# Cross-attention and feed-forward on one core: the first feed-forward tiles' steps placed between the last attention steps

## The chip, the cores and the metric

The kernel runs on one core of a Trainium2 chip. The time is the device time of one execution in microseconds (us); the median of three runs before the change is 1123.33 us (1121.52 to 1124.31). Five engines work from queues of their own, in order: TensorE (PE; its weight loads are listed as PEld), VectorE (DVE), ScalarE (ACT), GpSimd (POOL) and SyncE (SP), which issues all DMAs. They wait for each other by semaphores alone.

## The reference

x is (32, 100, 512), the context (32, 361, 512), both fp32. There are 16 query heads in 4 groups of key and value heads, 32 wide.

```
a   = layernorm(x)
Q   = a @ Wq / sqrt(32);  K = ctx @ Wk;  V = ctx @ Wv          (K, V shared by 4 heads)
w   = softmax(Q K^T + slope[head] * (key - query), masked)
x1  = x + (w V) @ Wo
z   = layernorm(x1)
h   = silu(bit(z, w_gate)) * bit(z, w_up)                      (512 -> 2048)
h   = rms_norm(h) * ln_weight
out = x1 + bit(h, w_down)                                      (2048 -> 512)
bit(x, w): x rounded to 8 bits by its row's largest value, w to -1, 0, 1 by its mean size
```

## The kernel before

Everything is written out by hand: each engine has one function with its instructions in order, and `wait_ge(semaphore, count)` (`after` is the same, left out for counts of 0 or less) says what it waits for. There is no planner.

**Stages.** After the weights are made ternary and the queries projected, `slot(b)` on each engine handles a batch b of attention, B = 32 batches in all. A slot works on several batches at once: it projects keys and values of b + 1, makes the scores of b by query (`scores_by_query`, L557; eight steps, two halves of four), takes their maxima on VectorE (`maxima`, L1302), and makes the scores of b - 1 by key (`scores_by_key`, L581; two halves of three tiles), whose exponentials ScalarE puts into `probs` (`exponentials`, L885). POOL adds the three key tiles of `probs` (`add_probs`, L1058 and L1062). PE multiplies `probs` with V (`weigh_values`, L594) and the sums with ones (`denominators`, L606). VectorE makes reciprocals (`invert`, L1311, four per batch) and the normalised output in `attn_t` (`normalise_out`, L1318). So PE runs `slot` for B + 2 values and VectorE for B + 3, the last ones with little in them.

A score product by query waits for the maximum before it, since both use banks 0 and 1; a score product by key waits for the exponential before it, in banks 2 and 3. `put_shift` (L893) writes the maxima into the queries that the products by key read.

**Feed-forward.** The 3200 tokens are NTT = 25 tiles of 128. `project_out` (L673) multiplies `attn_t`, split into a high and a low part (`at_hi` on ScalarE, L948; `at_lo` on POOL, L1129), with Wo, split too (`wo_hi` on ScalarE, L938; `wo_lo` on VectorE, L1356). `add_residual` (L1369) gives x1, POOL the deviation (`f_deviation`), ScalarE the normalised `xm_sb` (`normal_tile`, L955), VectorE its scales (`scale_x`, L1382) and rounding (`quantise_x`, L1395, L1399), PE and ScalarE its transpose (`transpose_quantised`, L684; `save_xq`, L963). Then `gate` and `up` (L690) are made in quarters of 512, with `silus` (L972), `gate_hidden` (L1411), `weigh_hidden` on POOL (L1108, it reads `lnw_sb`), the rounding of the hidden row and `down` (L733). `tile(i)` on each engine holds these steps for tile i and those that run ahead: `project_out(i + 2)`, `scale_x(i + 1)`, `split_attn(i + 3)`.

**The join.** PE, ScalarE, POOL and VectorE (in `add_residual(0)`) wait for `norm_done` to reach B, the last batch normalised, ahead of their part of the feed-forward; SP waits for it ahead of the loads of the x tiles and of `lnw_sb`. Wo is loaded ahead of that wait, into `wo_raw`, a part of `h_sb`. The feed-forward buffers lie over those of attention: memory is taken from the same place after attention's are given back.

Eight PSUM banks of 512 fp32 columns are shared by both stages: attention has scores by query in 0 and 1, by key in 2 and 3, the output in 4, the denominators in 5, and 6 and 7 for the rest. The feed-forward:

```
GATE_AT = (6, 5, 0, 7)
UP_AT = (2, 4, 5, 2)
WO_AT, XT_AT, HT_AT, DOWN_AT = 1, 6, (3, 5), 3
```

Of the kernel before, what the change touches and what calls it, by code (L numbers as in the profile page):

```python
# [11 lines left out]
F32 = mybir.dt.float32  # L12
# [53 lines left out]
def xattn_ffn(nc, x, ctx, mask, wq, wk, wv, wo, w_gate, w_up, w_down, ln_w,  # L66
# [25 lines left out]
    with ExitStack() as whole:  # L92
# [107 lines left out]
        h_sb = ffn("h_sb", [P, 2, F], F32)  # L200
        wo_raw = h_sb[:, 0, :].rearrange("p (c n) -> p c n", n=D)
# [3 lines left out]
        lnw_sb = ffn("lnw_sb", [P, F], F32)  # L205
        x1_sb = ffn("x1_sb", [P, 4, D], F32)
# [4 lines left out]
        silu_sb = ffn("silu_sb", [P, 2, 512], F32)  # L211
        hw_sb = ffn("hw_sb", [P, F], F32)
        h_round = ffn("h_round", [P, F], F32)
        hq_sb = ffn("hq_sb", [P, F], BF16)
        hq_t = ffn("hq_t", [P, FB, P], BF16)
        sq_sb = ffn("sq_sb", [P, F], BF16)
        out_sb = ffn("out_sb", [P, 2, D], F32)
# [3 lines left out]

        sc = ffn("sc", [P, 4, 12], F32)
        AMAX, CLIP, INV, QX, GSC, USC, MS, HCLIP, HINV, QH, DSC, SPARE = range(12)
        sums = ffn("sums", [P, 4, 4], F32)
        late.close()
# [6 lines left out]
        den_bank = banks[:, 5, :]  # L232

# [25 lines left out]
        def exps_before(b, h, t):  # L259
            return 2 * NT * b + NT * h + t  # L260

# [5 lines left out]
        def _(sp):  # L267
# [128 lines left out]
            sp.wait_ge(s["norm_done"], B)  # L396
# [10 lines left out]
            load_tile(1)  # L407
            sp.dma_start(lnw_sb[:], ln_w.rearrange("(o f) -> o f", o=1).broadcast_to([P, F])
# [11 lines left out]
        def _(pe):  # L420
# [179 lines left out]
            def denominators(b):  # L600
# [4 lines left out]
                for g in range(GROUPS):  # L605
                    last = nc.tensor.matmul(den_bank[DH * g:DH * (g + 1), 0:QCOL], ones[0:TILE_N[0], 0:DH],  # L606
                                            psum2[0:TILE_N[0], g * QCOL:(g + 1) * QCOL], start=True, stop=True)
# [47 lines left out]
            for b in range(B + 2):  # L655
                slot(b)


            pe.wait_ge(s["norm_done"], B)
# [34 lines left out]
            def gate(i, q):  # L694
                if not 0 <= i < NTT:
                    return
                if q == 0:
# [7 lines left out]
            def up(i, q):  # L705
                if not 0 <= i < NTT:
                    return
                if q == 2:
# [29 lines left out]
            def tile(i):  # L738
                gate(i, 0)
                gate(i, 1)  # L740
                up(i, 0)
# [12 lines left out]
            for i in range(-2, NTT + 1):  # L754
                tile(i)
# [3 lines left out]
        def _(act):  # L759
# [145 lines left out]
            def slot(b):  # L905
# [6 lines left out]
                save_keys(b + 1)  # L912
                exponentials(b - 1, 1, 0)
                save_out(b - 2)
                exponentials(b - 1, 1, 1)
# [16 lines left out]
            for b in range(B + 2):  # L932
                slot(b)


            act.wait_ge(s["f_wo_in"], 16 * GROUPS)
            for c in range(HPG):
                nc.scalar.copy(wo_hi[:, c, :], wo_raw[:, c, :]).then_inc(s["f_woh"], 1)  # L938
            act.wait_ge(s["norm_done"], B)
# [4 lines left out]
            def split_attn(i):  # L944
                if not 0 <= i < NTT:
                    return
                after(act, s["f_wo"], i - 1)
# [68 lines left out]
            for i in range(-3, NTT + 1):  # L1016
# [4 lines left out]
        def _(pool):  # L1021
# [32 lines left out]
            def add_probs(b, h):  # L1054
# [4 lines left out]
                                        probs[0:TILE_N[0], 1, part], ALU.add).then_inc(s["psum_half"], 1)  # L1059
                pool.wait_ge(s["exp_saved"], exps_before(b, h, NT))  # L1060
# [4 lines left out]
            for b in range(B):  # L1065
                add_probs(b, 0)
                add_probs(b, 1)


            pool.wait_ge(s["norm_done"], B)  # L1070
            pool.wait_ge(s["f_step"], 4)
# [52 lines left out]
            def low_attn(i):  # L1124
                if not 0 <= i < NTT:
                    return
                pool.wait_ge(s["f_ath"], i + 1)
# [15 lines left out]
            for i in range(-3, NTT + 1):  # L1143
                if i == 0:
                    pool.wait_ge(s["f_lnw_in"], 16)
# [4 lines left out]
        def _(dve):  # L1150
# [154 lines left out]
            def invert(b, n):  # L1305
# [5 lines left out]
                nc.vector.reciprocal(rden[:, n, :], den_bank[:, n * S:(n + 1) * S]).then_inc(s["inv_ok"], 1)  # L1311
# [10 lines left out]
            def slot(b):  # L1322
# [7 lines left out]
                maxima(b, 0, 3)  # L1330
# [199 lines left out]
```

## Time and profile before

| what | value |
|---|---|
| median of three runs | 1123.33 us |
| profiled execution | 1124.21 us, its span 1122.4 us |
| TensorE busy | 996.9 us, 89% |
| VectorE busy | 849.1 us, 76% |
| ScalarE busy | 742.6 us, 66% |
| GpSimd busy | 527.3 us, 47% |
| mean granted TensorE clock | 0.948 of 2.4 GHz |

Times of the trace count from the start of the span. A row of a timeline merges like instructions that follow each other ("x4"); in brackets stands how long the engine sat idle before it and who released it. A window's clock is a share of TensorE's full clock. Attention's slots fill the time until about 737 us, the feed-forward the rest from about 742 us. In the profile `x1_sb` is shown as `x_sb` and `psum2` as `psum`.

### The profile page before, as it was taken

What the parts mean: (1) busy time and instruction counts of PE and PEld (TensorE: products, weight loads), DVE (VectorE), ACT (ScalarE), POOL (GpSimd) and SP (SyncE); (2) the same over time, 40 slices, a digit from 0 to 9 for tenths busy, and PEclk for the clock granted to TensorE, in tenths of its full rate; (3) what the DMA queues carried; (4) which work ended last, traced back from release to release, by engine and by line L of the source; (5) the groups of instructions that cost most, each with busy time, mean ns of one, the idle gap of its engine ahead of it and who ended that gap; (6) DMA issues with size and microseconds to landing.
All of it is one profiled execution on the core that took longest, in us unless ns stands there. A gap on an engine that the chain in (4) does not pass through costs nothing.

```text
span 1122.4 us, 17898 instructions
## 1 busy us (share of the span) xinstructions
PE 996.9 (89%) x6001; PEld 685.3 (61%) x6038; DVE 849.1 (76%) x1396; ACT 742.6 (66%) x1292; POOL 527.3 (47%) x635
## 2 busy tenths in 40 slices
PE   2654987879999999999999999758999999999997
PEld 2542987767667777677776777324555555555553
DVE  3547655357888888888888888657999999999996
ACT  3656544347777777777776776626777777777775
POOL 0003222014554445544455544446777666666763
PEclk9656998989999999999999999868999999999999
DMA  8922466865555555555555554310111111111100
GB/s 315 272 88 74 160 230 238 289 205 166 172 159 166 171 171 166 162 169 165 178 159 171 169 160 119 79 65 11 38 39 38 38 38 39 38 38 39 39 29 29
DMA packets 75865, 142.82 MB, mean 127 GB/s; under 512 B 7486, under 2 KB 34878, under 8 KB 75614
## 3 DMA queue, kind: packets, MB, share of 16 engines
q1 hardware_dynamic: 75774, 141.68, 39.9%
q8 instruction: 49, 0.80, 0.3%
q14 instruction: 42, 0.34, 0.1%
HBM read 95.12 MB, written 47.55 MB: 127 GB/s over the span
## 4 chain that ended last, share of the span: by engine, by line
PE 74%; DMA 6%; issue 5%; DVE 5%; SPq 4%; ACT 4%; POOL 2%; POOLq 0%; ACTq 0%; DVEq 0%
PE banks L690 15%; PE banks L518 10%; PE banks L557 9%; PE banks L733 7%; PE banks L594 7%; PE banks L581 6%; PE banks L673 6%; PE banks L511 4%; DMA x_sb<-in_x_dram 4%; PE banks L606 2%; PE banks L478 2%; PE banks L724 2%; PE banks L545 1%; ACT v_t L866 1%; PE banks L436 1%
## 5 line engine op out<-in xcount | busy, mean ns | idle before, releaser
L1302 DVE TENSOR_REDUCE neg_max<-banks 100x2 f32<-100x724 f32 x256 | 234.0, 914 | 102.7 <-PE banks L557 99.5
L1058 POOL TENSOR_TENSOR psum<-probs 128x800 f32<-128x800 f32 x64 | 122.5, 1915 | 260.3 <-PE banks L606 229.6
L885 ACT ACTIVATE probs<-banks 128x800 f32<-128x800 f32 (+1 forms) x192 | 161.5, 841 | 72.9 <-PE banks L581 72.2
L1108 POOL TENSOR_TENSOR hw_sb<-h_sb,lnw_sb 128x512 f32<-128x512 f32 x100 | 141.4, 1436 | 42.1 <-DVE h_sb L1411 42.1
L557 PE MATMUL banks<-k_st,q_st 105*100 105x362 f32 x512 | 141.2, 357 | 9.5 <-DVE neg_max L1302 4.9
L1062 POOL TENSOR_TENSOR psum<-psum,probs 128x800 f32<-128x800 f32 x64 | 121.2, 1894 | 10.8 <-ACT probs L885 2.2
L557 PEld LDWEIGHTS banks<-k_st,q_st 105*100 105x100 f32 x512 | 73.1, 167 | 60.1 <-DVE neg_max L1302 32.2
L581 PE MATMUL banks<-q_st,k_st 105*128 105x400 f32 (+1 forms) x384 | 102.7, 349 | 3.9 <-ACT probs L885 3.9
L1311 DVE RECIPROCAL rden<-banks 128x100 f32<-128x100 f32 x128 | 97.9, 770 | 9.3 <-PE banks L606 9.3
L690 PE MATMUL banks<-gate_t,xq_t 128*128 128x512 bf16 x387 | 95.2, 384 | 2.4 <-ACT xq_t L963 1.8
L690 PE MATMUL banks<-up_t,xq_t 128*128 128x512 bf16 x389 | 96.6, 381 | 0.6
L1411 DVE SCALAR_TENSOR_TENSOR h_sb<-banks,sc,silu_sb 128x512 f32<-128x512 f32 x100 | 74.4, 750 | 25.3 <-PE banks L690 22.5
L733 PE MATMUL banks<-down_t,hq_t 128*128 128x512 bf16 x387 | 91.5, 379 | 1.5 <-ACT hq_t L998 0.8
L893 ACT ACTIVATE q_st<-banks,shift_pick 4x200 fp32r<-4x200 f32 x256 | 87.2, 409 | 2.6 <-PE banks L570 1.0
L1034 POOL TENSOR_TENSOR neg_mean<-moments,minus_one 100x1 f32<-100x1 f32 x32 | 10.8, 338 | 162.5 <-DVE moments L1236 91.9
L851 ACT CAST ctx_hi<-banks 128x362 fp32r<-128x362 f32 x128 | 58.9, 462 | 40.5 <-PE banks L511 39.6
L594 PE MATMUL banks<-probs,v_sb 128*32 128x400 f32 (+1 forms) x768 | 85.7, 521 | 0.0
L972 ACT ACTIVATE silu_sb<-banks,sc 128x512 f32<-128x512 f32 x100 | 67.9, 686 | 21.5 <-PE banks L690 18.9
L511 PE MATMUL banks<-ident,ctx_sb 128*128 128x128 f32 (+1 forms) x384 | 63.1, 274 | 12.9 <-ACT v_t L866 10.3
L581 PEld LDWEIGHTS banks<-q_st,k_st 105*128 105x128 f32 (+1 forms) x384 | 67.5, 185 | 7.4 <-ACT probs L885 3.7
L690 PEld LDWEIGHTS banks<-gate_t,xq_t 128*128 128x128 bf16 x400 | 39.3, 99 | 49.5 <-ACT xq_t L963 1.8
L511 PEld LDWEIGHTS banks<-ident,ctx_sb 128*128 128x128 f32 (+1 forms) x384 | 44.5, 140 | 40.5 <-issue 35.3
(153 smaller groups left out, 2231.2 us busy)
## 6 DMA issues: line engine op xcount, KB each, us to landing
q_st<-q_scratch SPq DMA_DIRECT2D x64, 328.1 KB, 3.3
k_st<-k_scratch SPq DMA_DIRECT2D x64, 297.0 KB, 3.6
ctx_sb<-in_ctx_dram SPq DMA_DIRECT2D x64, 256.0 KB, 2.9
q_scratch<-q_hi SPq DMA_DIRECT2D x16, 800.0 KB, 5.5
k_scratch<-k_hi SPq DMA_DIRECT2D x64, 181.0 KB, 2.8
ctx_sb<-in_ctx_dram SPq DMA_DIRECT2D x32, 210.0 KB, 3.5
x_sb<-in_x_dram SPq DMA_DIRECT2D x32, 200.0 KB
q_scratch<-q_lo SPq DMA_DIRECT2D x8, 800.0 KB, 8.6
```

Source lines behind the costliest of these rows:

```text
L511: last = nc.tensor.transpose(work(c + 1)[:, TILE_AT[t]:TILE_AT[t] + TILE_N[t]], ctx_sb[0:TILE_N[t], b % 2, t, c * P:(c + 1) * P], ident[0: ...
L518: last = nc.tensor.matmul(work(bank)[:, 0:KP], w[:, c, :], src[:, c, :], start=(c == 0 and w is hi and src is ctx_hi), stop=(c == DB - 1 a ...
L557: last = nc.tensor.matmul(sq_bank[0:S, g % 2, 0:KP], q_st[0:ROWS, b % 2, g, r * S:(r + 1) * S], k_st[0:ROWS, b % 2, g, :], start=True, sto ...
L581: last = nc.tensor.matmul(st_bank[0:TILE_N[t], g % 2, 0:QCOL], k_st[0:ROWS, b % 2, g, TILE_AT[t]:TILE_AT[t] + TILE_N[t]], q_st[0:ROWS, b % ...
L594: last = nc.tensor.matmul(o_bank[DH * g:DH * (g + 1), 0:QCOL], v_sb[0:TILE_N[t], b % 2, t, DH * g:DH * (g + 1)], probs[0:TILE_N[t], t, g * ...
L690: last = nc.tensor.matmul(banks[:, bank, :], xq_t[:, c, :], w[:, c, q * 512:(q + 1) * 512], start=(c == 0), stop=(c == DB - 1))
L733: last = nc.tensor.matmul(banks[:, DOWN_AT, :], hq_t[:, c, :], down_t[:, c, :], start=(c == 0), stop=(c == FB - 1))
L885: nc.scalar.activation(probs[0:k, t, 2 * h * QCOL:2 * (h + 1) * QCOL].rearrange("p (g q) -> p g q", g=2), st_bank[0:k, :, 0:QCOL], ACT.Exp ...
L1058: nc.gpsimd.tensor_tensor(psum2[0:TILE_N[0], part], probs[0:TILE_N[0], 0, part], probs[0:TILE_N[0], 1, part], ALU.add).then_inc(s["psum_ha ...
L1062: nc.gpsimd.tensor_tensor(psum2[0:TILE_N[0], part], psum2[0:TILE_N[0], part], probs[0:TILE_N[0], 2, part], ALU.add).then_inc(s["psum_ok"], 1)
L1108: nc.gpsimd.tensor_tensor(hw_sb[:, part], h_sb[:, i % 2, part], lnw_sb[:, part], ALU.mult).then_inc(s["f_hw"], 1)
L1302: nc.vector.tensor_reduce(neg_max[0:S, h, :, SHIFT_AT + r], sq_bank[0:S, :, 0:KP], AX_X, ALU.max, negate=True).then_inc(s["max_done"], 1)
```

## The change

The order of the feed-forward's first steps and attention's last ones is written as one on each engine. Wo is split inside slot 31; `at_hi` of tiles 0 and 1 too. The output projections of tiles 0 and 1 stand between the last score products by key; the denominators, reciprocals and product of the last batch stand inside tile 0, and these denominators get bank 7. The waits for all of `norm_done` become waits for the batches that a tile reads (`batches_of`) and waits for the banks that are taken over. The buffers are laid out anew, so that those that are written early do not lie over what the last batch still reads: `wo_raw` is now `x1_sb`. SP's load of `lnw_sb` waits for the last score product by key. Loops over slots up to B - 1 and tiles from 1 on keep their order. Context lines are mostly left out here:

```diff
@@ buffers and banks @@
-h_sb = ffn("h_sb", [P, 2, F], F32)
-wo_raw = h_sb[:, 0, :].rearrange("p (c n) -> p c n", n=D)
...
-lnw_sb = ffn("lnw_sb", [P, F], F32)
-x1_sb = ffn("x1_sb", [P, 4, D], F32)
...
-silu_sb = ffn("silu_sb", [P, 2, 512], F32)
-hw_sb = ffn("hw_sb", [P, F], F32)
-h_round = ffn("h_round", [P, F], F32)
-hq_sb = ffn("hq_sb", [P, F], BF16)
-hq_t = ffn("hq_t", [P, FB, P], BF16)
-sq_sb = ffn("sq_sb", [P, F], BF16)
-out_sb = ffn("out_sb", [P, 2, D], F32)
...
+lnw_sb = ffn("lnw_sb", [P, F], F32)
+h_round = ffn("h_round", [P, F], F32)
+sq_sb = ffn("sq_sb", [P, F], BF16)
+h_sb = ffn("h_sb", [P, 2, F], F32)
+hw_sb = ffn("hw_sb", [P, F], F32)
+gap = ffn("gap", [P, P + 8], F32)
+x1_sb = ffn("x1_sb", [P, 4, D], F32)
+wo_raw = x1_sb
+silu_sb = ffn("silu_sb", [P, 2, 512], F32)
+hq_sb = ffn("hq_sb", [P, F], BF16)
+hq_t = ffn("hq_t", [P, FB, P], BF16)
+out_sb = ffn("out_sb", [P, 2, D], F32)
...
+last_den_bank = banks[:, 7, :]
...
 def exps_before(b, h, t):
...
+def batches_of(i):
+    return min(B, (P * (i + 1) - 1) // S + 1)
+def den_home(b):
+    return last_den_bank if b == B - 1 else den_bank
...
 def steps_before(b, h, r):
...
@@ SyncE @@
-    sp.wait_ge(s["norm_done"], B)
...
     def load_tile(i):
...
+    sp.wait_ge(s["st_ready"], exps_before(B - 1, 1, NT))
...
@@ TensorE @@
-            last = nc.tensor.matmul(den_bank[DH * g:DH * (g + 1), 0:QCOL], ones[0:TILE_N[0], 0:DH],
+            last = nc.tensor.matmul(den_home(b)[DH * g:DH * (g + 1), 0:QCOL], ones[0:TILE_N[0], 0:DH],
...
-    for b in range(B + 2):
-        slot(b)
-    pe.wait_ge(s["norm_done"], B)
...
     def gate(i, q):
...
+        if i == 0:
+            if q == 1:
+                pe.wait_ge(s["inv_ok"], HPG * (B - 1))
+            elif q == 3:
+                pe.wait_ge(s["inv_ok"], HPG * B)
...
     def up(i, q):
...
+        if i == 0 and q == 0:
+            pe.wait_ge(s["exp_saved"], exps_before(B, 0, 0))
+        if i == 0 and q == 1:
+            pe.wait_ge(s["o_saved"], B)
...
     def tile(i):
...
+        if i == 0:
+            denominators(B - 1)
...
-    for i in range(-2, NTT + 1):
+    for b in range(B):
+        slot(b)
+    scores_by_key(B - 1, 0, 1)
+    transpose_shift(B - 1, 1)
+    project_out(0)
+    scores_by_key(B - 1, 0, 2)
+    denominators(B - 2)
+    scores_by_key(B - 1, 1, 0)
+    scores_by_key(B - 1, 1, 1)
+    project_out(1)
+    scores_by_key(B - 1, 1, 2)
+    for t in range(NT):
+        weigh_values(B - 1, t)
+    transpose_quantised(0)
+    for i in range(NTT + 1):
...
@@ ScalarE @@
+        if b == B - 1:
+            split_wo()
...
+        if b == B - 1:
+            split_attn(0)
+            split_attn(1)
...
-    for b in range(B + 2):
-        slot(b)
-    act.wait_ge(s["f_wo_in"], 16 * GROUPS)
-    for c in range(HPG):
-        nc.scalar.copy(wo_hi[:, c, :], wo_raw[:, c, :]).then_inc(s["f_woh"], 1)
-    act.wait_ge(s["norm_done"], B)
+    def split_wo():
+        act.wait_ge(s["f_wo_in"], 16 * GROUPS)
+        for c in range(HPG):
+            nc.scalar.copy(wo_hi[:, c, :], wo_raw[:, c, :]).then_inc(s["f_woh"], 1)
...
     def split_attn(i):
...
+        act.wait_ge(s["norm_done"], batches_of(i))
...
-    for i in range(-3, NTT + 1):
+    for b in range(B):
+        slot(b)
+    exponentials(B - 1, 0, 1)
+    put_shift(B - 1, 1)
+    exponentials(B - 1, 0, 2)
+    exponentials(B - 1, 1, 0)
+    save_out(B - 2)
+    exponentials(B - 1, 1, 1)
+    exponentials(B - 1, 1, 2)
+    normal_tile(0)
+    save_out(B - 1)
+    split_attn(2)
+    save_xq(0)
+    for i in range(NTT + 1):
...
@@ GpSimd @@
-    def add_probs(b, h):
+    def add_first(b, h):
...
+    def add_last(b, h):
+        part = slice(2 * h * QCOL, 2 * (h + 1) * QCOL)
...
-    for b in range(B):
-        add_probs(b, 0)
-        add_probs(b, 1)
-    pool.wait_ge(s["norm_done"], B)
-    pool.wait_ge(s["f_step"], 4)
+    def add_probs(b, h):
+        add_first(b, h)
+        add_last(b, h)
...
     def low_attn(i):
...
+        pool.wait_ge(s["norm_done"], batches_of(i))
...
-    for i in range(-3, NTT + 1):
-        if i == 0:
-            pool.wait_ge(s["f_lnw_in"], 16)
+    for b in range(B - 1):
+        add_probs(b, 0)
+        add_probs(b, 1)
+    pool.wait_ge(s["f_step"], 4)
+    low_attn(0)
+    low_attn(1)
+    add_first(B - 1, 0)
+    f_deviation(0)
+    add_last(B - 1, 0)
+    add_first(B - 1, 1)
+    product_scales(0)
+    add_last(B - 1, 1)
+    low_attn(2)
+    pool.wait_ge(s["f_lnw_in"], 16)
+    pool.wait_ge(s["den_ready"], B)
+    for i in range(NTT + 1):
...
@@ VectorE @@
-        nc.vector.reciprocal(rden[:, n, :], den_bank[:, n * S:(n + 1) * S]).then_inc(s["inv_ok"], 1)
+        nc.vector.reciprocal(rden[:, n, :], den_home(b)[:, n * S:(n + 1) * S]).then_inc(s["inv_ok"], 1)
...
     def normalise_out(b):
...
+        if b == B - 1:
+            scale_steps()
+            split_wo(0)
+            split_wo(1)
...
+        if b == B - 1:
+            split_wo(2)
+            split_wo(3)
...
-    for b in range(B + 3):
-        slot(b)
-    dve.wait_ge(s["f_step"], 3)
-    nc.vector.tensor_scalar(w_step[:], w_mean[:], 1.0 / QP, None, ALU.mult).then_inc(s["f_step"], 1)
-    dve.wait_ge(s["f_woh"], HPG)
-    for c in range(HPG):
+    def scale_steps():
+        dve.wait_ge(s["f_step"], 3)
+        nc.vector.tensor_scalar(w_step[:], w_mean[:], 1.0 / QP, None, ALU.mult).then_inc(s["f_step"], 1)
+    def split_wo(c):
+        dve.wait_ge(s["f_woh"], c + 1)
...
     def add_residual(i):
...
-        if i == 0:
-            dve.wait_ge(s["norm_done"], B)
...
+        if i == 0 and q == 0:
+            dve.wait_ge(s["pv_done"], NT * B)
+            dve.wait_ge(s["psum_ok"], 2 * B)
...
     def tile(i):
...
+        if i == 0:
+            for n in range(HPG):
+                invert(B - 1, n)
+            normalise_out(B - 1)
...
-    for i in range(-2, NTT + 1):
+    for b in range(B):
+        slot(b)
+    invert(B - 3, 3)
+    normalise_out(B - 3)
+    add_residual(0)
+    for n in range(HPG):
+        invert(B - 2, n)
+    scale_x(0)
+    quantise_x(0)
+    normalise_out(B - 2)
+    add_residual(1)
+    for i in range(NTT + 1):
...
```

## Rows read from the trace of the kernel before

**Rows 1.** Windows: stretch in us; busy us (instructions) by engine; PE clock, DMA share, GB/s.

```profile
700.00:720.00 20.00, 16.20 (x94) 8.71 (x94) 14.61 (x18) 12.06 (x24) 13.39 (x8) 0.93 0.47 119
...
740.00:760.00 20.00, 8.58 (x28) 6.17 (x28) 12.25 (x20) 2.66 (x5) 5.86 (x9) 0.67 0.27 92
...
1000.00:1100.00 100.00, 98.98 (x551) 54.70 (x561) 90.71 (x155) 75.41 (x105) 68.75 (x111) 1.00 0.11 35
```

**Rows 2.** Windows of 2 us in the join, same columns.

```profile
718.00:720.00 2.00, 2.00 (x10) 0.53 (x10) 0.54 (x1) 0.84 (x1) 1.86 (x2) 0.50 0.00 0
...
730.00:732.00 2.00, 1.07 (x7) 0.55 (x10) 1.97 (x4) 0.85 (x2) 1.86 (x2) 0.50 0.00 0
```

**Rows 3.** Chain of waits in order of time: start us, us, what.

```profile
712.87 0.81 PE banks L606 x8
...
742.25 4.54 DVE wo_lo L1356 x4
...
746.93 4.98 PE banks L673 x12
...
757.15 1.49 DVE x_round L1395
...
781.36 2.76 PE banks L673 x12
...
795.62 2.77 PE banks L673 x12
```

**Rows 4.** Timeline of TensorE: start us, us, line, output and inputs, shapes, count.

```profile
708.09 0.55 PE L557 MATMUL banks<-k_st,q_st 105*100 105x362 f32 x2
...
730.95 1.00 PE L581 MATMUL banks<-q_st,k_st 105*106 105x400 f32 x2 [0.93 <-ACT probs L885]
...
737.38 1.45 PE L606 MATMUL banks<-psum,ones 128*32 128x400 f32 x8 [2.18 <-POOL psum L1062]
...
759.15 0.61 PE L684 MATMUL banks<-ident_bf,xq_sb 128*128 128x128 bf16 x4 [3.28 <-DVE xq_sb L1399]
...
760.84 3.19 PE L690 MATMUL banks<-gate_t,xq_t 128*128 128x512 bf16 x7 [1.08 <-ACT xq_t L963]
...
773.84 1.90 PE L690 MATMUL banks<-gate_t,xq_t 128*128 128x512 bf16 x7 [0.68 <-ACT xq_t L963]
```

**Rows 5.** Timeline of ScalarE, same columns.

```profile
711.29 0.84 ACT L885 ACTIVATE probs<-banks 106x800 f32<-106x800 f32 x1
...
735.79 2.18 ACT L938 CAST wo_hi<-h_sb 128x512 fp32r<-128x512 f32 x4
...
742.21 1.14 ACT L948 CAST at_hi<-attn_t 128x512 fp32r<-128x512 f32 x2 [4.24 <-DVE attn_t L1318]
...
755.01 0.81 ACT L955 ACTIVATE xm_sb<-x_sb,frstd 128x512 f32<-128x512 f32 x1 [11.67 <-POOL frstd L1100]
```

**Rows 6.** Timeline of VectorE; the last row counts one line (ns min/median/max).

```profile
714.22 0.92 DVE L1302 TENSOR_REDUCE neg_max<-banks 100x2 f32<-100x724 f32 x1 [1.47 <-PE banks L557]
...
738.87 2.69 DVE L1311 RECIPROCAL rden<-banks 128x100 f32<-128x100 f32 x4 [5.30 <-PE banks L606]
...
768.86 1.61 DVE L1411 SCALAR_TENSOR_TENSOR h_sb<-banks,sc,silu_sb 128x512 f32<-128x512 f32 x2 [0.67 <-PE banks L690]
...
L1318 DVE TENSOR_TENSOR attn_t<-o_sb,rden x32: 564/568/1719, 278.3 to 741.6; 128x400 f32<-128x400 f32 x32
```

**Rows 7.** Timeline of GpSimd.

```profile
719.76 1.89 POOL L1062 TENSOR_TENSOR psum<-psum,probs 128x800 f32<-128x800 f32 x1
...
742.99 3.24 POOL L1129 TENSOR_TENSOR at_lo<-attn_t,at_hi 128x512 fp32r<-128x512 f32 x2 [5.67 <-ACT at_hi L948]
```

**Rows 8.** SyncE's timeline, then DMA issues: count, KB each, us to landing.

```profile
704.92 1.76 SPq L395 DMA_DIRECT2D h_sb<-in_L_xattn_Wo_dram  x4
...
h_sb<-in_L_xattn_Wo_dram SPq DMA_DIRECT2D x4, 256.0 KB, 6.9
...
lnw_sb<-in_L_ffn_ln_weight_dram SPq DMA_DIRECT2D x1, 1024.0 KB, 8.4
```

## The prediction

> **What bounds the kernel now.** Batches are numbered 0 to 31, token tiles 0 to 24, halves 0 and 1, quarters 0 to 3.
>
> I read the windows first [rows 1]. In the feed-forward stage TensorE is busy 98.98 of 100 us and VectorE 90.71, so TensorE sets the pace: the output projections on the chain start at 781.36 and 795.62 [rows 3], a tile takes 14.26 us. Between the stages TensorE is busy 16.20 us in 700 to 720 and 8.58 us in 740 to 760, at mean clocks of 0.93 and 0.67 [rows 1]. The finer windows [rows 2] tell why: at 718 to 720 and at 730 to 732 the granted clock is 0.50, which is 1.2 of 2.4 GHz. In the second TensorE is busy 1.07 of 2 us: attention's last batch has no projections to fill the gaps.
>
> The chain of waits [rows 3] gives the serial path of the join: denominators of batch 31, reciprocals and product on VectorE, wo_lo, the first output projection (4.98 us at the low clock, 2.76 us when warm), then normalising and rounding of tile 0, and the first gate product at 760.84. The second tile's gate product starts at 773.84 [rows 4]. From there nothing in the order of the work changes, and the kernel needs 348.6 us to the end of its span of 1122.4 us. So the question is only: at what time does the gate product of tile 1 start after the change?
>
> **The change part by part.** The loops before batch 31 keep their order on every engine, so I start at 708.09, where the first score product of slot 31 starts [rows 4].
>
> *Loads.* The four DMAs of Wo are issued at 704.92 to 706.68 and land a median of 6.9 us after issue [rows 8]; the last should land at 706.3 + 6.9 = 713.2. Until now nobody wanted them before 735.79 [rows 5]. The two x tiles go onto SP's queue right behind, where before they waited for the last norm_done, and are covered. lnw_sb takes 8.4 us to land [rows 8]. It is issued after the last score product by key, about 738, and lands about 746.5; the first hidden quarter can want it at about 751, so it costs nothing with 4 us of cover. Were the cover gone, it would cost the overshoot one for one.
>
> *Slot 31 on ScalarE.* The exponential at 711.29 ends at 712.14. Then ScalarE must wait for Wo until 713.2 and make four casts, 2.18 us [rows 5]: 715.4. Only then comes the next exponential, which before started within 1 us of the one at 711.29 ending. Behind it go o_sb and two at_hi casts, 1.14 us [rows 5], before the next exponential. Queued behind them is PE's score product by key, which needs the bank that the exponential empties.
>
> *Slot 31 on VectorE.* The maximum at 714.22 ends at 715.1 [rows 6]. Two wo_lo splits follow, 4.54/4 = 1.14 us each [rows 3], and w_step, a small operation: 717.5. A reciprocal, 2.69/4 = 0.67 us or a little more [rows 6], and the next maximum starts at 718.3. Without the splits it would start at 715.9. PE's next score product waits for each maximum, so this is 2.4 us of delay on the path. Three more rounds follow. With full-clock matmuls the maxima end at 719.2, 720.8 and 722.6 (0.9 of VectorE and 0.7 to 0.9 of TensorE each), two further splits take until 724.9, and the last maximum ends at 725.8. With the 0.50 clock in 717 to 723 the matmuls of these rounds take 1.8 more: 727.6. The idle of PE in this slot grows, so I take the later end, close to the low-clock windows of [rows 2]: with the transpose of the shift, the first output projection starts at 728.0. POOL's at_lo (3.24 us for two, [rows 7]) can start when its last addition of batch 30, which ends at 721.65 now [rows 7], has moved by some 2 us, and the first is done by 725.5: in time.
>
> *From there to the first gate product*, PE, ScalarE and VectorE are serial: output projection of tile 0, 2.8 [rows 3]; four score products by key (half 0 tile 2, then half 1) and the three exponentials between them [rows 5]: 4 x 0.5 + 3 x 0.85 = 4.55, the last of them after the second projection (a pair of these products takes 1.00 us at the low clock, [rows 4], so 0.5 at the full one); output projection of tile 1, 2.8; xm after the last exponential, 0.81 [rows 5]; from its end at 755.82 to x_round at 757.15, 1.33 [rows 3]; from there to the transposes at 759.15, 2.0 [rows 4]; and on to the gate product at 760.84, 1.7 [rows 4]. The sum is 2.8 + 4.55 + 2.8 + 0.81 + 1.33 + 2.0 + 1.7 = 16.0, and some six hand-overs of an estimated 0.1 in its first part add 0.6: 16.6. The denominators, the product with V, the reciprocals of batch 30 (2.69, [rows 6]) and POOL's additions (1.9 each, [rows 7]) lie beside it. Gate product of tile 0 at 744.6 if the clock is full. The bound from the other side has both projections at the low clock, 4.98 instead of 2.76 [rows 3], and the score products doubled: + 4.4 + 2.0, 751. Solid work brought the clock back in 740 to 760, whose mean is 0.67 [rows 1] although it was 0.50 at the projection's start, and two projections are solid work; I take a surcharge of 1.0: 745.6, which is 15.2 us earlier than 760.84.
>
> *Tile 0 grows.* Before, it took 13.0 us from gate to gate [rows 4]. Now the denominators of batch 31 stand between its products (0.81 us warm, [rows 3], to 1.45 at the low clock, [rows 4]), and VectorE makes four reciprocals, 2.69, and the product into attn_t, 0.57 to 1.72 [rows 6], between its second and third hidden quarter. Gate quarter 3 waits for those reciprocals, because the denominators lie in its bank. After them VectorE still has scale_x(1), two hidden quarters and the rounding of tile 1, on which the next gate product waits. VectorE had 0.67 us of slack there [rows 6]. So 0.81 + 2.69 + 0.57 - 0.67 = 3.4 at the least and 1.45 + 2.69 + 1.72 - 0.67 = 5.2 at the most; POOL is weighing the first quarters at that time, so I take 4.2. What was removed from the join is thus in part given back inside tile 0. Gate product of tile 1: 745.6 + 13.0 + 4.2 = 762.8, against 773.84: 11.0 us earlier.
>
> *The rest.* The new layout, the constant waits (norm_done by batch, f_woh by piece, den_ready) that are met long before in steady tiles, and the second home of the last denominators change no instruction of a steady tile: 0, with VectorE's idle, (100 - 90.71) x 0.1426 = 1.3 us a tile [rows 1], as cover. wo_raw now lies in x1_sb; its last reader ends by 727 and its first writer, the residual of tile 0, comes at 731.
>
> A rule that speaks against the splits' new place: the product into attn_t, which reads two SBUF tensors, takes 1.72 us while POOL adds and 0.57 us when POOL is idle [rows 6]. The Trainium skill, SBUF - State Buffer, section "SBUF: two separate sides", says that the port pair which VectorE and GpSimd share is an exclusive lock, held for a whole instruction. The trace agrees, with 1.72 against 0.57. By that rule each split in slot 31 can wait for the rest of a whole POOL addition; this is the second rival below.
>
> **Sum.** The profiled execution took 1124.21 us (span 1122.4), 0.9 above the median of 1123.33. Span after: 1122.4 - 11.0 = 1111.4; the median: 1123.33 - 11.0 = 1112.3.
>
> **The rivals.**
> *The clock stays low over the whole join.* For it: every stretch without projections fell to 0.50 [rows 2], and the new slot 31 has more idle time. Against: two projections are added just there. Then gate 0 at 751, tile 0 grows by 5.2: 751 + 18.2 = 769.2, 4.6 us earlier: 1118.7.
> *The splits are locked out.* Each of the four waits for the rest of a 1.9 us addition [rows 7]: 0.57 + up to 1.9 instead of 1.14, less where they follow each other; some 2.4 us in all. 1112.3 + 2.4 = 1114.7. For it: POOL makes its four additions of batch 30 in this slot, until 721.65 [rows 7], so one is under way at most times. Against: the mean of 1.14 already holds such waits.
> *All at full clock and 3.4 in tile 0*: projection at 726.2, gate 0 at 742.8, gate 1 at 759.2: 14.6 us earlier, 1108.7.
> *The tiles get longer (slower than before).* The mechanism: VectorE and POOL fall into another phase after the new start, so that in each tile two more of VectorE's operations meet a POOL operation, at 1.15 us each (1.72 - 0.57, [rows 6]). VectorE has about 1.3 us idle in 14.26; 2.3 us more makes it the bound and the period 15.2: 24 x 0.95 = 23 us, less 11: 1135. It decides from 1.8 us more a tile. Against: every tile from the third has the same phase, although the first two ran in another.
> *The change does not overlap anything*, because one in-order wait (f_wol or f_x1ok on PE) closes up the join: 1123.
>
> **How the numbers follow.** The forecast about 1112 has 0.53, the low clock 0.14, the lock-out 0.12, the full gain 0.14, longer tiles 0.04, no effect 0.03. The range 1106.8 to 1118.7 takes in the first four to their ends. About 0.3% (3.4 us) is what a measurement of this kernel can tell from no change. Faster by more than that (below 1120): 0.93; within: 0.03; slower: 0.04.
>
> **What would show it.** The gate product of tile 1 starts near 763; the period stays at 14.26. wo_hi is cast at 713 to 715.5 with a wait for a DMA ahead of it; two wo_lo splits stand at 715 to 718 and two ahead of the last maximum; L673 has a group near 728 and one near 735; in tile 0 the reciprocals stand ahead of gate quarter 3 with PE waiting for them, and that tile takes 17 us. Wrong, if the period of the steady tiles moves, if the slots before 31 do, or if PE waits for lnw_sb's product or for at_lo.

## The result, and the profile after

The changed kernel takes 1111.95 us in the median of four runs (1108.35 to 1113.37), the kernel before 1123.5 in the same comparison: a ratio of 0.9895, with the 95% interval 0.9866 to 0.9924. The forecast was 1112.3. A second comparison (below) gives 0.9914, 0.9892 to 0.9935. The profiled execution took 1113.2 us with a span of 1111.4, 11.0 us below the 1122.4 of before. The time was met to within half a microsecond, but not all of it where I had put it, as the rows tell.

Windows of the kernel after, columns as in [rows 1]:

```profile
700.00:720.00 20.00, 14.88 (x79) 7.34 (x79) 15.12 (x19) 13.28 (x27) 11.03 (x6) 0.75 0.49 126
720.00:740.00 20.00, 16.28 (x97) 8.75 (x90) 11.93 (x19) 8.66 (x15) 14.58 (x13) 0.91 0.18 66
740.00:760.00 20.00, 14.89 (x55) 6.61 (x56) 12.69 (x21) 8.02 (x12) 8.36 (x13) 0.74 0.06 15
1000.00:1100.00 100.00, 98.81 (x558) 52.98 (x555) 88.86 (x152) 75.15 (x104) 66.60 (x109) 1.00 0.10 33
```

TensorE is now busy 14.88, 16.28 and 14.89 us in the three stretches of the join, where the kernel before had 16.20 in 700 to 720 and 8.58 in 740 to 760 [rows 1]. The steady stage is as before: TensorE 98.81 of 100 us, and tile 1 takes 14.27 us from gate product to gate product.

Timeline of TensorE after: the first score product of slot 31, the gate products of tile 0 (first and last quarter) and of tile 1.

```profile
705.11 0.55 PE L564 MATMUL banks<-k_st,q_st 105*100 105x362 f32 x2
...
743.14 3.60 PE L692 MATMUL banks<-gate_t,xq_t 128*128 128x512 bf16 x8 [0.68 <-ACT xq_t L993]
...
753.29 1.04 PE L692 MATMUL banks<-gate_t,xq_t 128*128 128x512 bf16 x4 [2.58 <-DVE rden L1367]
...
761.42 0.82 PE L692 MATMUL banks<-gate_t,xq_t 128*128 128x512 bf16 x3 [0.68 <-ACT xq_t L993]
```

These answer [rows 4]. Slot 31 starts at 705.11 instead of 708.09, tile 1's gate product at 761.42 instead of 773.84. I call the time between the two the join: 65.75 us before, 56.31 after, 9.4 less. The other 1.6 us of the 11.0 are not the join's: 3.0 lie ahead of slot 31, and 1.4 come back after tile 1's start, which the kernel before needed 348.6 us to finish from and this one 350.0. The last row of TensorE shows why. The same sixteen products of tile 24's `down`, before and then after:

```profile
1115.54 3.63 PE L733 MATMUL banks<-down_t,hq_t 128*128 128x512 bf16 x16
```

```profile
1103.11 5.08 PE L744 MATMUL banks<-down_t,hq_t 128*128 128x512 bf16 x16
```

They took 5.08 us instead of 3.63; the granted clock was 0.50 in 1104 to 1106 of the second trace.

Chain of waits of the kernel after, in order of time, the pieces that carry the argument:

```profile
713.18 2.90 DVE wo_lo L1417 x2
...
725.80 2.80 PE banks L675 x12
...
732.15 2.75 PE banks L675 x12
...
738.31 2.10 DVE x_round L1455
...
740.43 1.38 DVE xq_sb L1459
...
750.56 2.69 DVE rden L1367 x4
...
753.29 4.16 PE banks L692 x12
```

The two wo_lo splits are on the chain, then both projections at full speed (2.8 us; 4.98 in [rows 3]), then x_round and xq, 3.5 us where [rows 3] and [rows 4] gave 2.0, and at 750.56 the reciprocals of batch 31, for which TensorE waits.

### The profile page after: what moved, and what is told of

Read it like the earlier page. It is cut to its first block, busy times and chain, and to the rows that moved or that the text cites. A ratio compares the mean times of both kernels' runs of the same rounds, so it can differ in the third digit from the quotient of the medians.

```text
span 1111.4 us, 17960 instructions
## 1 busy us (share of the span) xinstructions
PE 997.2 (90%) x6038; PEld 683.2 (61%) x6038; DVE 847.7 (76%) x1396; ACT 741.9 (67%) x1292; POOL 528.2 (48%) x635
## 4 chain that ended last, share of the span: by engine, by line
PE 76%; DMA 6%; issue 4%; SPq 4%; ACT 4%; DVE 4%; POOL 0%; ACTq 0%; DVEq 0%
PE banks L692 16%; PE banks L525 10%; PE banks L564 9%; PE banks L744 8%; PE banks L601 7%; PE banks L588 6%; PE banks L675 6%; PE banks L518 4%; DMA x_sb<-in_x_dram 3%; PE banks L613 2%; PE banks L485 2%; PE banks L735 2%; PE banks L552 1%; ACT v_t L893 1%; DMA attn_t<-in_L_ffn_w_down_dram 1%
## 5 line engine op out<-in xcount | busy, mean ns | idle before, releaser
L692 PE MATMUL banks<-up_t,xq_t 128*128 128x512 bf16 x400 | 99.8, 383 | 0.0
L744 PE MATMUL banks<-down_t,hq_t 128*128 128x512 bf16 x400 | 95.8, 383 | 0.6 <-ACT hq_t L1028 0.5
```

The lines of the kernel that those rows point to most:

```text
L692: last = nc.tensor.matmul(banks[:, bank, :], xq_t[:, c, :], w[:, c, q * 512:(q + 1) * 512], start=(c == 0), stop=(c == DB - 1))
L744: last = nc.tensor.matmul(banks[:, DOWN_AT, :], hq_t[:, c, :], down_t[:, c, :], start=(c == 0), stop=(c == FB - 1))
```

## The experiments

The columns of the table are read from the traces: start of slot 31 (the first of its eight score products by query); the time from there to the first output projection and to tile 0's gate product; tile 0, from its gate product to tile 1's; the join, which is the sum of the two before; the rest up to the end of the span. Some groups of eight gate products show only seven records with 0.22 or 0.40 us more idle ahead of them, [rows 4]'s at 760.84 among them: their first record is missing, so a mark can be up to 0.4 us late, and smaller differences in a column say nothing.

| kernel | slot 31 starts | to projection | to gate 0 | tile 0 | join | rest |
|---|---|---|---|---|---|---|
| before | 708.09 | 38.84 | 52.75 | 13.00 | 65.75 | 348.6 |
| before, again | 708.45 | 38.31 | 51.59 | 12.70 | 64.29 | 348.6 |
| layout_only | 704.37 | 37.87 | 52.28 | 13.48 | 65.76 | 348.6 |
| splits_only | 707.58 | 38.00 | 52.35 | 13.26 | 65.61 | 348.5 |
| after | 705.11 | 20.47 | 38.03 | 18.28 | 56.31 | 350.0 |
| after, again | 703.14 | 20.45 | 38.42 | 17.73 | 56.15 | 348.3 |
| split_late | 707.69 | 17.35 | 36.83 | 18.16 | 54.99 | 349.8 |
| den_early | 708.01 | 19.48 | 37.24 | 12.33 | 49.57 | 350.2 |
| den_pool | 706.11 | 20.46 | 35.81 | 11.45 | 47.26 | 348.5 |
| den_pool, again | 709.09 | 19.61 | 35.11 | 12.29 | 47.40 | 350.2 |
| den_pool_warm | 709.45 | 19.40 | 34.95 | 11.30 | 46.25 | 350.2 |
| both_pool | 708.56 | 17.29 | 34.22 | 12.70 | 46.92 | 348.5 |
| both_fill | 708.35 | 18.85 | 35.76 | 11.44 | 47.20 | 348.6 |

**The changed kernel again.** No edit.

> The changed kernel, unchanged, for a second trace. Question: of the 11.0 us between the two traces, 3.0 lie ahead of the last attention slot (it starts at 705.11 against 708.09) and -1.4 behind tile 1's gate product, while the join itself gives 9.4 (65.75 us before, 56.31 after, from the slot's first score product to tile 1's first gate product). Theory A: the 3.0 and the 1.4 are spread of the setup stage and of TensorE's clock in the tail, unrelated to the change; then the join is again 56.3 within 1.5 us, while the slot's start lies anywhere in 703 to 709. Rival B: the new layout moves the early stages too; then the start is again at 705 within 0.5. Time by both about 1112.

Measured: 1112.69 us, ratio 0.9914 (0.9892 to 0.9935). The join is 56.15 against 56.31, the slot starts 2 us earlier still, and the rest is 348.3. In all thirteen traces the start lies between 703.14 and 709.45 in kernels that do the same work up to there, and with the new layout alone it covers that whole range. So the 3.0 and the 1.4 are within the spread; what the spread of the setup stage hangs on stays open.

**Only the splits.** Projections and all that follows stand again behind the last batch:

```diff
             scores_by_key(B - 1, 1, 2)
             for t in range(NT):
                 weigh_values(B - 1, t)
+            denominators(B - 1)
+            pe.wait_ge(s["norm_done"], B)
+            project_out(0)
+            project_out(1)
             transpose_quantised(0)
```

(with VectorE, ScalarE and GpSimd in the same order)

> Of the change only this stays: the new layout, the loads ahead, and Wo and at_hi/at_lo split inside the last slot. Output projections, residual and normalising of tile 0 stand again behind the last batch's norm_done, and the last batch's denominators, reciprocals and product stand ahead of them. Theory A (the gain comes from the overlap of the projections and of tile 0's normalising with the last exponentials; the splits in the slot cost about as much as they save): the splits take 4.5 us of wo_lo off the chain and delay the slot by about 4, so the time is 1120 to 1125. Rival B (the gain comes from the splits being off the chain): 1114 to 1118.

Measured: 1121.91 us, ratio 1.0005 (0.9988 to 1.0022), join 65.61. Theory A. Taking the splits of Wo off the chain gained nothing by itself: slot 31 gives it back, its last score product by query starts 17.3 us into the slot instead of 13.6. The gain of the join comes with laying the projections and tile 0's normalising beside the last exponentials. The early splits are what lets the projections stand there, since they read both parts of Wo; the overlap without them was not run.

**Only the layout.** The kernel before with the new list of buffers.

> The kernel before with the new layout of the feed-forward buffers and nothing else (wo_raw in x1_sb, the gap). Theory A (where a buffer lies costs nothing): 1121 to 1124, join 65 to 66 us, a steady tile 14.26 us. Rival B (the new places ease or load a port, and part of the gain is theirs): 1 us or more off, visible in the steady tile's period.

Measured: 1124.44 us, ratio 1.0011 (0.9997 to 1.0026); join 65.76, as the 65.75 of the kernel before; tile 1 takes 14.26. Theory A: where the buffers lie costs nothing that can be measured.

**The kernel before, again.** No edit.

> The kernel before, for a second trace. Nine other traces put the start of the last slot anywhere from 703.1 to 709.5, in kernels that are alike up to there. If that is spread and not the change, this one falls in the same band, and the join is again 64 to 66 us (65.75, 64.2 with the new layout, 65.6 with only the splits moved).

Measured: 1123.06 us in one run; slot at 708.45, join 64.29. (The 64.2 that the expectation gives the new layout was counted from the slot's second score product; it is 65.76.) The join before is thus 64.3 to 65.75, after 56.2 to 56.3: 8.0 to 9.6 us.

**Denominators and reciprocals ahead of tile 0.**

```diff
                 weigh_values(B - 1, t)
+            denominators(B - 1)
             transpose_quantised(0)
...
             add_residual(1)
+            for n in range(HPG):
+                invert(B - 1, n)
+            normalise_out(B - 1)
             for i in range(NTT + 1):
```

(and both taken out of `tile`)

> The changed kernel with one move: denominators of batch 31 ahead of tile 0's transpose, where PE idles 4.4 us, and its four reciprocals and product ahead of tile 0's hidden quarters, where VectorE idles 5.2 us, instead of inside tile 0. Theory A (tile 0's growth from 13.0 to 18.3 us is the reciprocals standing between its quarters, with PE waiting 2.6 us for them and the low clock that this idle brings): gate 0 to gate 1 falls to 13.0 to 14.5, the time by 4 to 5 us: about 1107.5. Rival B (the growth is the low clock of the stage, whatever the order): tile 0 stays above 16.5 and the time at 1110 to 1112.

Measured: 1108.56 us, ratio 0.9876 (0.9859 to 0.9892) beside 0.9914 of the changed kernel on the same chip. Timeline of TensorE, then a row of the chain of waits:

```profile
742.08 0.88 PE L613 MATMUL banks<-psum,ones 128*32 128x400 f32 x8 [2.75 <-POOL psum L1107]
743.77 0.40 PE L686 MATMUL banks<-ident_bf,xq_sb 128*128 128x128 bf16 x4 [0.82 <-DVE xq_sb L1458]
...
745.25 8.18 PE banks L692 x31
```

The denominators at 742.08 wait for GpSimd's addition, in time TensorE has to spare; the products of tile 0 (31 of its 32 are on record) then run as one piece, 8.18 us, with no wait for a reciprocal. Tile 0 takes 12.33, a little below the 13.0 to 14.5 expected, although the clock was 0.53 in 746 to 748 here too. The join is 49.57, 6.6 to 6.7 less, and the time 4.1 less than the changed kernel's 1112.69, inside the 4 to 5 expected. Theory A.

**The splits later in slot 31.** ScalarE's casts behind `put_shift(31, 0)`, VectorE's wo_lo two behind the maximum of half 1 step 1 and two behind the last:

```diff
                 maxima(b, 0, 3)
-                if b == B - 1:
-                    scale_steps()
-                    split_wo(0)
-                    split_wo(1)
                 invert(b - 2, 0)
                 maxima(b, 1, 0)
                 invert(b - 2, 1)
                 maxima(b, 1, 1)
+                if b == B - 1:
+                    scale_steps()
+                    split_wo(0)
+                    split_wo(1)
```

> The changed kernel with the splits moved inside slot 31: ScalarE's casts of Wo behind put_shift (no wait for the load of Wo), at_hi behind the next exponential, VectorE's first two wo_lo behind the maximum of half 1 step 1 and the last two behind the last maximum. Theory A (the splits ahead of a maximum and an exponential are on the path and cost the slot: projection of tile 0 starts 20.5 us after the slot's first product, against 17.5 without them): it starts at 17.5 to 18.5 and the time falls by 2 to 3 us, to 1109 to 1110. Rival B (the path runs through the last exponentials and POOL's at_lo, the slot's delay has slack behind it): no more than 0.7 us, 1111 to 1112.

Measured: 1114.49 us, ratio 0.9936 (0.9921 to 0.995): not faster than the changed kernel, and both theories' times missed. The place was right, the projection starts after 17.35 us instead of 20.5. But look at it in the chain of waits, and at two windows before and in it:

```profile
725.34 4.23 PE banks L675 x12
...
733.11 2.76 PE banks L675 x12
```

```profile
722.00:724.00 2.00, 2.00 (x11) 0.26 (x10) 1.41 (x2) 0.00 (x0) 2.00 (x3) 0.50 0.00 0
726.00:728.00 2.00, 2.00 (x6) 1.57 (x5) 0.60 (x2) 1.27 (x4) 0.00 (x0) 0.50 0.00 0
```

The first projection takes 4.23 us, the second 2.76; the granted clock was 0.50 from 722 on. So 1.4 of the 3.1 us that the projection started earlier went to the clock. The join is 1.2 to 1.3 shorter; the time does not show it, since slot 31 starts 2.6 to 4.6 us later than in the changed kernel's two traces and the tail has the low clock. Whether the later start is chance in this kernel too, its four runs can't tell.

**GpSimd out of the way of the rounding.** den_early, and:

```diff
             add_first(B - 1, 1)
+            add_last(B - 1, 1)
             product_scales(0)
-            add_last(B - 1, 1)
-            low_attn(2)
             pool.wait_ge(s["f_lnw_in"], 16)
             pool.wait_ge(s["den_ready"], B)
+            low_attn(2)
```

> den_early, and on GpSimd the last addition of batch 31 stands ahead of product_scales(0), at_lo of tile 2 behind the wait for the denominators. In the traces of the changed kernel, of its repeat and of den_early, x_round and xq of tile 0 take 2.1 + 1.4 us while GpSimd makes that addition and at_lo; alone they take 0.5 and 0.4. Theory A (they wait for each other, so moving GpSimd's work off them gives the time back): x_round + xq at 2.0 or less, join (first score product of the last slot to tile 1's first gate product) 49.6 - 1.5 = 48 us, time about 1.5 below den_early. Rival B (something else hides it: the denominators or the transpose become late): join 49 to 50, no change. What of den_early came from the order inside tile 0 stays: den_early joined in 49.6 against 56.3 and 56.2 of the changed kernel.

Measured: 1104.29 us, ratio 0.9843 (0.982 to 0.9866), join 47.26. VectorE's timeline, then GpSimd's:

```profile
739.29 0.74 DVE L1454 TENSOR_SCALAR x_round<-xm_sb,sc 128x512 f32<-128x512 f32 x1
740.07 0.43 DVE L1458 TENSOR_SCALAR xq_sb<-x_round 128x512 bf16<-128x512 f32 x1
```

```profile
737.88 1.88 POOL L1107 TENSOR_TENSOR psum<-psum,probs 128x800 f32<-128x800 f32 x1
...
741.14 1.26 POOL L1171 TENSOR_TENSOR at_lo<-attn_t,at_hi 128x512 fp32r<-128x512 f32 x1 [0.91 <-DMA lnw_sb<-in_L_ffn_ln_weight_dram]
```

x_round and xq take 0.74 + 0.43 instead of 2.09 + 1.37: x_round starts in the last 0.5 us of GpSimd's addition, xq runs in the gap before at_lo. The join got 2.3 shorter than den_early's; 0.9 of that is tile 0 (11.45 against 12.33), which ran at another clock. Theory A. The chain of waits now takes another way:

```profile
730.94 1.88 POOL psum L1100
...
733.97 1.91 POOL psum L1107
735.88 1.87 POOL psum L1100
...
737.88 1.89 POOL psum L1107
...
739.81 0.88 PE banks L613 x8
```

From 730.94 on it runs through GpSimd's four additions of batch 31 and the denominators that need them, no longer through VectorE's rounding: TensorE's transposes stand behind the denominators in its order. VectorE's xq is done at 740.50 and the denominators end at 740.69, so of what comes sooner on VectorE alone nothing more can be gained here.

**Filling products ahead of tile 0.**

```diff
+            for n in range(8):
+                nc.tensor.matmul(banks[:, 0, :], down_t[:, n, 0:P], gate_t[:, 0, 0:512], start=True, stop=True)
             denominators(B - 1)
             transpose_quantised(0)
```

> den_pool, and PE makes eight more bf16 matmuls of 128x512 (1.7 us, into bank 0, their result is never read) in its idle time between the last product with V and the last denominators. Theory A (the low clock at tile 0's first products comes from that idle stretch, and costs about 1.7 us there): the granted clock stays 1.0 through tile 0's first products, 8 of them take 1.9 instead of 3.6 us, and the join is 1 to 2 us shorter than den_pool's. Rival B (VectorE and ScalarE bound tile 0 anyway, with the table load and four reciprocals between): clock up, but the join the same within 0.5 us. Rival C (the clock falls all the same, as 1.7 us of work is too little).

Measured: 1107.14 us, ratio 0.985 (0.9826 to 0.9874), join 46.25. It decides nothing: in the trace of den_pool the clock was at 1.00 in tile 0 without them, so of Theory A this pair says nothing. The second trace of den_pool did fall to 0.50 there (last section), that of both_fill, without these eight products, did not; whether they hold the clock stays open.

**Both orders together.** den_pool with split_late's order in slot 31.

> den_pool with split_late's order inside slot 31. In split_late the projection of tile 0 started 17.35 us after the slot's first product instead of 20.5, as forecast, but it took 4.23 instead of 2.8 us, at a clock of 0.50, and the join got only 1.2 us shorter (54.99 against 56.2); its time, 1114.5, was not lower than the changed kernel's 1112 to 1112.7, with a head that was 2.6 to 4.6 us later than in the two traces of the changed kernel. Theory A (the time of split_late was the head's spread; the join counts): join 46 to 47.5 and the time 1 below den_pool. Rival B (split_late's order costs something that the join does not show): the time 1 to 3 above den_pool.

Measured: 1105.28 us, ratio 0.9846 (0.9824 to 0.9869). Projection after 17.29 us, but 4.30 long, and the join 46.92, 0.3 to 0.5 less than den_pool's two. Neither theory's time is told apart from den_pool's.

**Filling products in slot 31.** Three such groups, of four, four and six, behind the score products of half 0 step 3 and half 1 step 0 and behind the first product with V.

> both_pool with fourteen filling bf16 matmuls (128x512, 0.22 us each, into bank 7, never read) in PE's idle gaps of slot 31. In both_pool the clock fell to 0.50 at about 722 and the projection of tile 0 took 4.30 instead of 2.8 us, products before it 1.5 more. Theory A (the idle gaps of the slot bring the low clock, and it takes back half of what the later splits gave): the clock stays at 1.0, tile 0's projection takes 2.8, the join 44 to 45 against 46.9. Rival B (the filling matmuls delay the slot by as much, since the gaps are short and PE is in order): projection 2.8, but it starts 1 to 2 us later, join 46 to 47. Rival C: the clock falls all the same.

Measured: 1105.27 us, ratio 0.9852 (0.982 to 0.9884), join 47.20, 0.3 more than both_pool's. A window of both_pool, then three of both_fill, then two rows of both_fill's chain:

```profile
724.00:726.00 2.00, 2.00 (x13) 1.10 (x6) 2.00 (x4) 0.15 (x1) 2.00 (x2) 0.50 0.00 0
```

```profile
724.00:726.00 2.00, 1.22 (x12) 0.55 (x4) 2.00 (x3) 0.89 (x2) 2.00 (x2) 1.00 0.00 0
726.00:728.00 2.00, 0.80 (x3) 0.68 (x4) 2.00 (x3) 1.30 (x4) 0.51 (x1) 0.91 0.00 0
728.00:730.00 2.00, 2.00 (x7) 1.52 (x6) 0.96 (x2) 0.00 (x0) 0.00 (x0) 0.50 0.00 0
```

```profile
724.54 2.53 DVE wo_lo L1424 x2
...
727.20 4.58 PE banks L683 x12
```

The clock holds at 1.00 where it had fallen in both_pool and split_late, so the filling products kept it up there, as far as one trace of each can tell. But the last maximum stands 0.5 us later in the slot than in both_pool, and the last two wo_lo behind it take 2.53 us instead of 1.28: GpSimd's at_lo is under way. TensorE waits 2 us for them, the clock falls behind that wait (0.91, then 0.50), and the projection takes 4.58. It starts 18.85 us into the slot instead of 17.29. None of the three theories is met: Theory A's clock holds but not its projection and join; the delay of Rival B is there (1.6 us), at a projection that is not 2.8; the clock falls as in Rival C, only later. The join would be longer still, had tile 0 not run at the full clock (11.44 against 12.70).

**den_pool again.** No edit.

> den_pool once more, for the best version: by the traces it is the head's spread that parts den_pool, its filled form and both_pool. Expected join 46.5 to 48, time 1104 to 1106, some 0.984 of before.

Measured: 1106.01 us, ratio 0.9853 (0.9828 to 0.9879), join 47.40. This is the version to keep. By the ratios to the kernel before it is 0.4 to 0.7% below the changed kernel, and it adds no work; the later splits (both_pool) and the products ahead of tile 0 (den_pool_warm) win 0.3 to 1.2 us of join that no time shows, the fills in slot 31 none.

## Why the prediction was right, and where it was not

*The chain picture and the flat steady stage*: right. Period 14.27, layout nothing, loads covered (GpSimd, VectorE and TensorE never waited for lnw_sb in the changed kernel; it landed 4.7 us after its issue, where I had 8.4). One sign that I had named for being wrong did come up, slot 31's start moved by 3.0 us, but the repeats put that within the spread of identical code.

*Wo's landing and the casts*: right. Times from the slot's start: casts expected at 5.1, seen at 5.4; the exponential behind them at 7.3, seen at 7.45. ScalarE's timeline:

```profile
710.48 2.18 ACT L967 CAST wo_hi<-x_sb 128x512 fp32r<-128x512 f32 x4 [1.34 <-DMA x_sb<-in_L_xattn_Wo_dram]
712.56 0.83 ACT L912 ACTIVATE probs<-banks 128x800 f32<-128x800 f32 x1
```

*VectorE in slot 31*: the mechanism right, terms off both ways. Expected 19.9 us to the projection, measured 20.5. The maximum behind the first two splits was expected 10.2 us into the slot and came at 11.6; from there it took 8.9 us where I had 9.7. Two wo_lo took 2.99 us, not 2.28, while GpSimd added; a second pair took 1.28, and there GpSimd's two at_lo took 4.08 where [rows 7] has 3.24: the other side waited. VectorE's timeline, then GpSimd's:

```profile
713.10 2.99 DVE L1417 TENSOR_TENSOR wo_lo<-x_sb,wo_hi 128x512 fp32r<-128x512 f32 x2
...
722.40 1.28 DVE L1417 TENSOR_TENSOR wo_lo<-x_sb,wo_hi 128x512 fp32r<-128x512 f32 x2
```

```profile
713.30 2.23 POOL L1108 TENSOR_TENSOR psum<-psum,probs 128x800 f32<-128x800 f32 x1
715.62 2.19 POOL L1101 TENSOR_TENSOR psum<-probs 128x800 f32<-128x800 f32 x1
...
721.98 4.08 POOL L1172 TENSOR_TENSOR at_lo<-attn_t,at_hi 128x512 fp32r<-128x512 f32 x2
```

So the price of such a split is 0.64 or 1.5 and depends on who comes first; the mean of [rows 3]'s four hid it. That is the second rival's mechanism, but not its price: the first pair, which lies on the chain, cost 0.7 us more, all four together 4.27 us and not more than the 4.54 of before. The Trainium skill, SBUF — State Buffer, section "SBUF: two separate sides", has it as an exclusive lock on a shared port pair, held for the whole instruction, between a GpSimd operation and a VectorE operation that has two SBUF inputs or runs in a two-port mode. The trace agrees, with 2.99 against 1.28 us: wo_lo reads two SBUF tensors. x_round and xq read one; moving GpSimd's addition and its at_lo gave them 2.3 us back (den_pool), and whether they run in such a mode no run shows.

The clock also fell in the slot sooner than I took it, at 710 instead of 717, which is 5 us into the slot instead of 9. The order of the work alone does not set this: in den_pool's two traces it fell about 4 and 7 us into the slot. Windows of 2 us, columns as in [rows 2]:

```profile
708.00:710.00 2.00, 1.29 (x8) 0.70 (x12) 1.58 (x3) 1.11 (x2) 0.00 (x0) 1.00 1.06 226
710.00:712.00 2.00, 1.98 (x10) 0.41 (x2) 0.00 (x0) 1.52 (x3) 0.72 (x1) 0.53 0.33 117
720.00:722.00 2.00, 2.00 (x11) 1.04 (x4) 0.42 (x1) 0.07 (x1) 1.86 (x2) 0.50 0.00 0
724.00:726.00 2.00, 2.00 (x16) 1.07 (x15) 1.70 (x3) 0.34 (x1) 2.00 (x2) 1.00 0.00 0
744.00:746.00 2.00, 2.00 (x6) 0.73 (x5) 0.00 (x0) 0.89 (x1) 0.00 (x0) 0.50 0.39 122
750.00:752.00 2.00, 0.71 (x4) 0.10 (x2) 2.00 (x4) 0.96 (x2) 2.00 (x2) 1.00 0.00 0
754.00:756.00 2.00, 2.00 (x8) 0.73 (x7) 1.12 (x5) 1.63 (x3) 0.33 (x2) 0.63 0.04 8
```

*From the projection to gate 0*: 17.6 expected, 17.56 measured, by luck: the errors cancel. I had added 1.0 for the low clock, and the clock was at 1.00 from 724 to 740; hand-overs took 0.4 of their 0.6, and from the transposes to the gate product it took 1.3 instead of the 1.7 that the missing record at 760.84 had made of it. And x_round with xq, taken at 2.0 from [rows 3] and [rows 4], took 3.5, since the change sets GpSimd's last addition and its at_lo exactly beside them. I had written that GpSimd's additions "lie beside it" and did not ask beside what.

*Tile 0*: 17.2 expected (3.4 to 5.2 more than 13.0), 18.28 and 17.73 measured. Here the step that failed is the size of what is given back. den_early shows it: without the denominators and reciprocals between the quarters tile 0 takes 12.33, so they cost 5.4 to 6.0 and not 4.2. I had summed durations. What the sum lacks is TensorE's clock: it waited 2.58 us for the reciprocals, the clock was 0.63 in 754 to 756 behind that wait, and the next twelve products took 4.16 us on the chain, where tile 1's first twelve took 2.76 at 1.00. That is 1.4 of the difference.

*The rivals*: the steady tiles did not get longer, the low clock did not hold over the whole join, the lock cost 0.7 us on the chain, and the change overlaps what it says.

*The sum*: the join fell by 8.0 to 9.6 us where I had 11.0. By its parts I had 19.9 + 17.6 + 17.2 = 54.7 us for it and 56.3 came, 0.6 more in the slot and 1.1 in tile 0. In the pair of traces the setup's spread made up for it, which is luck. The measured difference, 1.05% with 0.76 to 1.34%, holds both 9 and 11, so the time alone would not have told.

## What to carry to other kernels

Work laid over the end of a stage gains by what runs side by side, not by what leaves the chain: splitting Wo early was worth nothing by itself, and with the projections overlapped, which it makes possible, 8 to 9.6 us. Operations that are moved into a consumer's first tile cost their duration and the low clock that follows the wait; look for an idle stretch of both engines ahead of it first (here 4.4 us on TensorE and 5.2 on VectorE), which was worth 6.6 us. And where a serial VectorE operation decides the path, ask what GpSimd does at that moment. Products that only fill TensorE's gaps can keep its clock up and still gain nothing: in both_fill's one trace the operations behind them met others, and the clock fell at the next wait.

## What the runs showed of the hardware

The same kernel, den_pool, ran twice through the same order with tile 0 at different clocks. Windows 744 to 746 of the first and of the second trace:

```profile
744.00:746.00 2.00, 2.00 (x11) 0.88 (x9) 1.97 (x4) 1.99 (x4) 0.00 (x0) 1.00 0.02 4
```

```profile
744.00:746.00 2.00, 1.80 (x5) 0.70 (x5) 1.97 (x5) 0.23 (x1) 1.54 (x5) 0.50 0.48 131
```

Tile 0 took 11.45 and 12.29 us. The last sixteen products likewise took 3.63 us in eight of the thirteen traces and 4.9 to 5.3 in five, the changed kernel's first trace among the latter and its second among the former. So some 0.8 us in tile 0 and up to 1.7 at the end differ between executions of the same order of work, with the clock granted there. The Trainium skill, TensorE: Matmul & The Clock Gate, section "What's actually happening", says that the same kernel measures different numbers of slow matmuls from run to run; these rows agree, and show it far behind the kernel's start as well. Larger still is the spread ahead of slot 31, 6.3 us between the earliest and the latest start of thirteen traces: a single pair of traces can't be read to better than that unless it is cut at marks.

A VectorE operation can also be long in every tile: xq_sb took 1.40 us at the median of its 25 tiles, in the kernel before and in the changed one, and 0.43 at the least in the kernel before. TensorE sets the pace of the steady tiles [rows 1], so that costs nothing there; what it waits for was not tested.
